# A recurrence of 2048 steps: all gates by tanh, the state made by a scan on VectorE, and three unread matmuls of 448 columns in every step

## The chip, the cores and the metric

One core of one Trainium2 chip runs the kernel. The metric is the time on the device in microseconds (us), as the median of several executions. The engines are TensorE (PE in the profile, with its weight loads as PEld), VectorE (DVE), ScalarE (ACT), GpSimd (POOL) and SyncE (SP).

## What is computed

The input is x (2048 rows of 128) and an adjacency matrix. Four layers are added to x, one after the other: a masked graph attention, a feed-forward layer with a choice among 8 experts, a second graph attention, and a recurrent cell over the 2048 rows. The change is in the last of them:

```
xi, xg, xo = x @ U_i + b_i, x @ U_c + b_c, x @ U_o + b_o
def step(h, c):                 # once for each of the 2048 rows, h and c of 128 elements
    i = sigmoid(xi_t + h @ V_i)
    g = tanh(xg_t + h @ V_c)
    o = sigmoid(xo_t + h @ V_o)
    c_new = h * c + i * g
    h_new = o * tanh(c_new)
```

A gate f is in the reference too, but no output depends on it, and the kernel leaves it out. Every step needs h of the step before.

## The kernel before, in words

The kernel is one program, written engine by engine, with every wait on a semaphore written out by hand. Each engine executes its list in order. The first 528 us are the three layers ahead of the recurrence, and the normalisation and transposes of the recurrence's input.

In the recurrence the 128 elements of h and c lie on the 128 partitions, so that every operation of ACT and DVE has one to three elements in each partition. The parts of the gates that come from x are made for 64 steps at once: `gate_biases` (line 479) and `gate_inputs` (line 484) fill 64 columns of one PSUM bank for each gate, three banks for the current 64 steps and three for the next 64; the fills for the next half are issued in steps 2 to 7 of the current one, behind the step's own matmuls. The sum for a step is then completed in its column.

The product of h with V is split for precision. V is held as two 16-bit parts (`Vparts`), which multiply a rounded h, and a third, `Vlow`, which multiplies the remainder of h. So each gate has three matmuls of one column and there are nine in a step (lines 500 and 504). TensorE waits on `h_ready` for the rounded h, and at the third matmul on `low_ready` for the remainder.

A step, engine by engine:

- TensorE: three matmuls for i, three for g, three for o, each group followed by its own semaphore (`i_summed`, `g_summed`, `o_summed`).
- ScalarE: sigmoid of i to SBUF (line 658), tanh of g to PSUM (660), sigmoid of o twice into `Z` (662). Then the tanh of the new state in one operation (667): its input is g, its scale is i and its bias is h*c, both operands of one element per partition.
- VectorE: the negated o (987); a scan over three elements that rounds h (990, `h_ready`); a fused multiply and sum that gives the remainder of h (995, two instructions in the profile, `low_ready`); h itself (997); the new state once more, c = g*i + h*c (1000); and the product h*c for the next step (1003, `hc_ready`).

Behind the last step TensorE transposes all h back (521), VectorE adds x (1006), and SyncE stores.

Of the kernel before, what the change touches and what calls it, by code (L numbers as in the profile page):

```python
# [23 lines left out]
P = 128  # L24
# [24 lines left out]
def build_program(nc, a, out):  # L49
# [15 lines left out]
    with ExitStack() as ctx:  # L65
# [81 lines left out]
        c_, hc, sig_i = (region(SMALL + 2 * k, 2) for k in range(3))  # L147
# [4 lines left out]
        Z = region(SMALL + 24, 16, "p (q s) -> p q s", q=2)  # L152
        v_max = region(SMALL + 46, 1)
# [14 lines left out]
        def bank(k):  # L168
            return psum[:, k, :]
# [33 lines left out]
        i_summed, g_summed, o_summed = sem("i_summed"), sem("g_summed"), sem("o_summed")  # L203
        i_ready, g_ready, o_ready, tanh_ready = sem("i_ready"), sem("g_ready"), sem("o_ready"), sem("tanh_ready")
        o_negated, h_ready, low_ready = sem("o_negated"), sem("h_ready"), sem("low_ready")
# [69 lines left out]
        def _(pe):  # L275
# [197 lines left out]


            transpose_rows(3, range(2), b0=6)
# [18 lines left out]
            for t in range(N):  # L494
                    k, col, q = t // HALF % 2, t % HALF, t % 2

                    def gate_sum(gate, summed):
                        into = bank(NGATE * k + gate)[:, col:col + 1]
                        for part in range(1, -1, -1):
                            nc.tensor.matmul(into, Vparts[:, gate, part, :], h_steps[:, q, 2:3],  # L500
                                             start=False, stop=False, skip_group_check=True)
                        if gate == 0:
                            pe.wait_ge(low_ready, t + 1)
                        nc.tensor.matmul(into, Vlow[:, gate, :], h_low[:, q:q + 1],  # L504
                                         start=False, stop=True, skip_group_check=True).then_inc(summed, 1)
# [528 lines left out]
```

## Time and profile before

| | us |
|---|---|
| median of 3 executions | 2955.86 (2954.85 to 2957.86) |
| the profiled execution, its own time | 2956.47 |
| its span, first to last instruction | 2954.8 |
| PE busy (matmul) | 1386.3 (47%) |
| DVE busy | 1920.9 (65%) |
| ACT busy | 1449.6 (49%) |
| mean granted TensorE clock | 0.569 of full |

The span runs from the first to the last instruction; the execution's own time also holds what lies around it, 1.7 us here. Busy time of PE is the time that matmuls are in flight, with ends that are modelled. An engine's idle time costs nothing where another engine or a chain of waits sets the end. The clock column (PEclk) is the share of full speed that TensorE was granted: 1.00 is 2.4 GHz, 0.50 is 1.2 GHz.

### The profile page before, as it was taken

Reading aid. Unit: us, or ns where it says so; the run is one execution under the profiler, and the core shown is the slowest. Engines: PE = TensorE matmul, PEld = TensorE weight load, DVE = VectorE, ACT = ScalarE, POOL = GpSimd, SP = SyncE. Lnnn points to the kernel's source line nnn. Section 1 sums busy time; section 2 is a strip of 40 time slices with the busy share of each in tenths; the row PEclk is TensorE's granted clock in tenths of the full one; section 3 lists DMA queues with packets and bytes.
Section 4 is the critical chain, followed back from the end, with each engine's and each line's share of the span. In section 5 each row is a group of like instructions: output and inputs, shape, how many; then the busy total and the mean of one; then the engine's idle time right before and its main releaser. Section 6 shows DMA issues by size and latency. Waiting matters only on the chain.

```text
span 2954.8 us, 67705 instructions
## 1 busy us (share of the span) xinstructions
PE 1386.3 (47%) x20258; PEld 998.8 (34%) x20258; DVE 1920.9 (65%) x15110; ACT 1449.6 (49%) x8446; POOL 169.7 (6%) x130
## 2 busy tenths in 40 slices
PE   4989867444444444444444444444444444444433
PEld 4434422333333333333333333333333333333322
DVE  6557788666666666666666666666666666666666
ACT  5431123455555555555555555555555555555554
POOL 0530066000000000000000000000000000000000
PEclk8999978555555555555555555555555555555555
DMA  6010000000000000000000000000000000000000
GB/s 251 1 36 1 0 0 6 2 2 2 2 1 2 1 2 2 2 2 2 2 2 2 2 2 2 2 2 2 1 2 2 2 2 2 2 2 2 2 2 16
DMA packets 12829, 26.80 MB, mean 9 GB/s; under 512 B 1971, under 2 KB 9654, under 8 KB 10422
## 3 DMA queue, kind: packets, MB, share of 16 engines
q1 hardware_dynamic: 10406, 22.02, 2.1%
q8 instruction: 157, 2.57, 0.4%
q14 instruction: 202, 1.65, 0.2%
q10 hardware_dynamic: 2064, 0.55, 0.1%
HBM read 21.52 MB, written 1.05 MB: 8 GB/s over the span
## 4 chain that ended last, share of the span: by engine, by line
ACT 43%; PE 30%; DVE 17%; issue 9%; DMA 1%; SPq 0%; POOL 0%; DVEq 0%; POOLq 0%; ACTq 0%
ACT work L667 25%; PE psum L500 15%; DVE work L990 12%; ACT work L658 12%; ACT psum L660 5%; PE psum L504 5%; PE psum L419 4%; PE psum L360 2%; PE psum L371 1%; DVE work L902 1%; DMA work<-in_adj_dram 1%; DVE FT L939 1%; PE psum L399 1%; PE psum L290 1%; DVE X L946 0%
## 5 line engine op out<-in xcount | busy, mean ns | idle before, releaser
L500 PE MATMUL psum<-work,MASK 128*128 128x1 f16 x12288 | 814.9, 169 | 1443.1 <-DVE work L990 1429.0
L500 PEld LDWEIGHTS psum<-work,MASK 128*128 128x128 f16 x12288 | 647.3, 108 | 1630.3 <-DVE work L990 1629.2
L658 ACT ACTIVATE work<-psum 128x1 f32<-128x1 f32 x2048 | 350.7, 171 | 1139.4 <-PE psum L504 1139.4
L667 ACT ACTIVATE work<-psum,work 128x2 f32<-128x2 f32 x2048 | 722.4, 353 | 2.8 <-issue 2.8
L504 PE MATMUL psum<-work,MASK 128*128 128x1 f16 x6144 | 710.7, 172 | 0.0
L987 DVE TENSOR_SCALAR work<-work 128x1 f32<-128x1 f32 x2048 | 315.5, 154 | 527.1 <-ACT work L662 527.1
L504 PEld LDWEIGHTS psum<-work,MASK 128*128 128x128 f16 x6144 | 543.2, 104 | 0.0
L990 DVE TENSOR_TENSOR_SCAN work<-work 128x3 f16<-128x3 f32 x2048 | 341.5, 167 | 279.2 <-ACT work L667 5.9
L1000 DVE SCALAR_TENSOR_TENSOR work<-psum,work 128x1 f32<-128x1 f32 x2048 | 433.4, 212 | 0.0
L1003 DVE TENSOR_TENSOR work<-work 128x1 f32<-128x1 f32 x2048 | 325.8, 159 | 70.5
L662 ACT ACTIVATE work<-psum 128x2 f32<-128x2 f32 x2048 | 354.8, 173 | 0.0
L660 ACT ACTIVATE psum<-psum 128x1 f32<-128x1 f32 x2048 | 319.5, 156 | 0.0
L997 DVE TENSOR_TENSOR work<-work 128x1 f32<-128x1 f32 x2048 | 316.4, 154 | 0.0
L995 DVE CUSTOM_DVE_ANT_0 work<-work 128x3 f32<-128x3 f32 x2048 | 315.4, 154 | 0.0
L995 DVE DVE_READ_ACCUMULATOR2_ANT work<- 128x1 f16 x2048 | 174.6, 85 | 0.0
L264 POOL TENSOR_TENSOR work<-work 128x512 f32<-128x512 f32 x112 | 161.6, 1443 | 161.5 <-ACT work L608 129.2
L608 ACT ACTIVATE work<-FT 128x512 f32<-128x512 f32 x128 | 79.9, 630 | 148.6 <-DVE FT L939 54.7
L360 PE MATMUL psum<-work 128*128 128x512 f32 x128 | 78.3, 742 | 27.7 <-ACT work L608 25.3
L818 DVE SCALAR_TENSOR_TENSOR FT<-psum,MASKT 128x512 f32<-128x512 f32 x64 | 44.0, 691 | 50.2 <-PE psum L371 35.7
L360 PE MATMUL psum<-work,F 128*128 128x512 f32 x128 | 67.8, 613 | 6.1 <-ACT work L608 5.8
L479 PE MATMUL psum<-ones,MASK 1*128 1x64 f32 x192 | 65.4, 442 | 0.0
L484 PE MATMUL psum<-FT,MASK 128*128 128x64 f32 x192 | 64.2, 438 | 0.0
(142 smaller groups left out, 1061.4 us busy)
## 6 DMA issues: line engine op xcount, KB each, us to landing
work<-in_adj_dram SPq DMA_DIRECT2D x16, 1024.0 KB, 5.0
work<-in_L_ffn_Wd_dram SPq DMA_DIRECT2D x4, 512.0 KB, 6.2
out_dram<-work SPq DMA_DIRECT2D x4, 256.0 KB, 2.4
work<-in_L_ffn_bd_dram SPq DMA_DIRECT2D x1, 512.0 KB, 6.8
W<-in_L_ffn_W_dram ACTq DMA_DIRECT2D x1, 256.0 KB, 2.8
watt<-in_L_gnn_w_att_dram ACTq DMA_DIRECT2D x2, 64.0 KB, 6.9
work<-in_L_gnn_Wq_dram SPq DMA_DIRECT2D x1, 64.0 KB, 9.3
Wfc<-in_L_gnn_W_fc_dram ACTq DMA_DIRECT2D x1, 64.0 KB, 5.5
```

What stands on the lines that cost most here:

```text
L500: nc.tensor.matmul(into, Vparts[:, gate, part, :], h_steps[:, q, 2:3], start=False, stop=False, skip_group_check=True)
L504: nc.tensor.matmul(into, Vlow[:, gate, :], h_low[:, q:q + 1], start=False, stop=True, skip_group_check=True).then_inc(summed, 1)
L658: nc.scalar.activation(sig_i[:, q], bank(NGATE * k)[:, col:col + 1], ACT.Sigmoid, scale=1.0 / SCALE_V).then_inc(i_ready, 1)
L660: nc.scalar.activation(bank(6 + t % 2)[:, 0:1], bank(NGATE * k + 1)[:, col:col + 1], ACT.Tanh, scale=1.0 / SCALE_V).then_inc(g_ready, 1)
L662: nc.scalar.activation(Z[:, t % 2, 3:8:4], bank(NGATE * k + 2)[:, col:col + 1].to_broadcast([P, 2]), ACT.Sigmoid, scale=1.0 / SCALE_V).the ...
L667: nc.scalar.activation(Z[:, t % 2, 0:3:2], bank(6 + t % 2)[:, 0:1].to_broadcast([P, 2]), ACT.Tanh, bias=hc[:, q], scale=sig_i[:, q]).then_ ...
L987: v.tensor_scalar(z[:, 5:6], z[:, 3:4], -1.0, None, ALU.mult).then_inc(o_negated, 1)
L990: v.tensor_tensor_scan(h_steps[:, 1 - t % 2, 0:3], z[:, 2:5], rounding, 1.0, ALU.mult, ALU.add).then_inc(h_ready, 1)
L995: v.tensor_tensor_reduce(h_sums, z[:, 0:3], z[:, 5:8], SCALE_L, -ROUND_H * SCALE_L, ALU.mult, ALU.add, h_low[:, r]).then_inc(low_ready, 1)
L997: v.tensor_tensor(h, z[:, 2:3], z[:, 3:4], ALU.mult).then_inc(state_ready, 1)
L1000: v.scalar_tensor_tensor(c_[:, q], bank(6 + t % 2)[:, 0:1], sig_i[:, q], hc[:, q], ALU.mult, ALU.add).then_inc(state_ready, 1)
L1003: v.tensor_tensor(hc[:, r], h, c_[:, q], ALU.mult).then_inc(hc_ready, 1)
```

## The change

Gates i and o are written by tanh: sigmoid(x) = (1 + tanh(x/2)) / 2. Their weights, inputs and biases are halved ahead of the recurrence (three more operations on VectorE), so that all three gates are plain tanh of the sum.

- TensorE now issues both rounded parts of i, both of g, then waits for `low_ready`, then the remainders of i and g with one semaphore for both (`ig_summed`), then the three matmuls of o. Behind them come three matmuls of 448 columns with a 16-bit identity as weights (`keep_busy`). They write columns 64 to 511 of a bank of the other half, which nothing reads. 28 of the same matmuls are issued ahead of the recurrence, behind the last rows of the second graph attention and ahead of the transposes for the recurrence's input. The fills for the next half are issued in steps 56 to 61 instead of 2 to 7, behind the three matmuls.
- ScalarE has three operations in a step instead of four: one tanh for i and g together (two elements, from two banks), one for o, one for the state, with a constant scale and no operand per partition.
- VectorE makes the state by a scan over two elements, c' = (tanh_i * 1 + 1) * tanh_g + 2*h*c, which is twice the state and lies in PSUM; ScalarE's tanh scales it by 0.5. VectorE also turns o's tanh into o and into -o, in two operations. The separate addition for c (1000) is gone. The steps' last product, now h times c', goes to `CADD`.

```diff
+            def keep_busy(b, times):
+
+                for part in range(times):
+                    nc.tensor.matmul(bank(b)[:, HALF:CH], identity_b[:], MASKT[:, part % NGATE, 0:CH - HALF],
+                                     start=False, stop=False, skip_group_check=True)
+
+            keep_busy(1, 28)
             transpose_rows(3, range(2), b0=6)
...
                     pe.wait_ge(h_ready, t + 1)
-                    gate_sum(0, i_summed)
-                    gate_sum(1, g_summed)
-                    gate_sum(2, o_summed)
-                    if t - col + HALF < N and col in (2, 4, 6):
-                        gate_biases(1 - k, col // 2 - 1)
-                    if t - col + HALF < N and col in (3, 5, 7):
-                        gate_inputs(1 - k, col // 2 - 1, t - col + HALF)
-            pe.wait_ge(state_ready, 2 * N)
+                    rounded(0, 1)
+                    rounded(0, 0)
+                    rounded(1, 1)
+                    rounded(1, 0)
+                    pe.wait_ge(low_ready, t + 1)
+                    remainder(0)
+                    remainder(1).then_inc(ig_summed, 1)
+                    rounded(2, 1)
+                    rounded(2, 0)
+                    remainder(2).then_inc(o_summed, 1)
+                    keep_busy(NGATE * (1 - k) + 2, NGATE)
+                    if t - col + HALF < N and col in (56, 58, 60):
+                        gate_biases(1 - k, (col - 56) // 2)
+                    if t - col + HALF < N and col in (57, 59, 61):
+                        gate_inputs(1 - k, (col - 56) // 2, t - col + HALF)
+            pe.wait_ge(state_ready, N)
...
-            nc.scalar.preload_act_table(ACT.Sigmoid)
+            nc.scalar.preload_act_table(ACT.Tanh)
             copy_ft(3, b0=6)
             for t in range(N):
-                    k, col, q = t // HALF % 2, t % HALF, slice(t % 2, t % 2 + 1)
-                    act.wait_ge(i_summed, t + 1)
-                    nc.scalar.activation(sig_i[:, q], bank(NGATE * k)[:, col:col + 1], ACT.Sigmoid, scale=1.0 / SCALE_V).then_inc(i_ready, 1)
-                    act.wait_ge(g_summed, t + 1)
-                    nc.scalar.activation(bank(6 + t % 2)[:, 0:1], bank(NGATE * k + 1)[:, col:col + 1], ACT.Tanh, scale=1.0 / SCALE_V).then_inc(g_ready, 1)
+                    k, col, q = t // HALF % 2, t % HALF, t % 2
+                    act.wait_ge(ig_summed, t + 1)
+                    nc.scalar.activation(IG[:, q, 0:2], psum[:, NGATE * k:NGATE * k + 2, col], ACT.Tanh,
+                                         scale=1.0 / SCALE_V).then_inc(ig_ready, 1)
                     act.wait_ge(o_summed, t + 1)
-                    nc.scalar.activation(Z[:, t % 2, 3:8:4], bank(NGATE * k + 2)[:, col:col + 1].to_broadcast([P, 2]),
-                                         ACT.Sigmoid, scale=1.0 / SCALE_V).then_inc(o_ready, 1)
-
-                    act.wait_ge(g_ready, t + 1)
-                    act.wait_ge(hc_ready, t + 1)
-                    nc.scalar.activation(Z[:, t % 2, 0:3:2], bank(6 + t % 2)[:, 0:1].to_broadcast([P, 2]), ACT.Tanh,
-                                         bias=hc[:, q], scale=sig_i[:, q]).then_inc(tanh_ready, 1)
+                    nc.scalar.activation(o_tanh[:, q:q + 1], bank(NGATE * k + 2)[:, col:col + 1], ACT.Tanh,
+                                         scale=1.0 / SCALE_V).then_inc(o_ready, 1)
+                    act.wait_ge(c_ready, t + 1)
+                    nc.scalar.activation(Z[:, q, 0:3:2], bank(6 + q)[:, 1:2].to_broadcast([P, 2]), ACT.Tanh,
+                                         scale=0.5).then_inc(tanh_ready, 1)
...
+            for w in (V, U, gate_bias):
+                chain.step(v.tensor_scalar(w[:, 0:NGATE:2, :], w[:, 0:NGATE:2, :], 0.5, None, ALU.mult))
...
             for t in range(N):
-                z, q, r = Z[:, t % 2, :], slice(t % 2, t % 2 + 1), slice(1 - t % 2, 2 - t % 2)
+                z, q, r = Z[:, t % 2, :], t % 2, 1 - t % 2
                 h = HH[:, t:t + 1]
+                dve.wait_ge(ig_ready, t + 1)
+                dve.wait_ge(hc_ready, t + 1)
+                v.tensor_tensor_scan(bank(6 + q)[:, 0:2], IG[:, q, 0:2], CADD[:, q, 0:2], 1.0,
+                                     ALU.mult, ALU.add).then_inc(c_ready, 1)
                 dve.wait_ge(o_ready, t + 1)
-                v.tensor_scalar(z[:, 5:6], z[:, 3:4], -1.0, None, ALU.mult).then_inc(o_negated, 1)
+                v.tensor_scalar(z[:, 3:8:4], o_tanh[:, q:q + 1].to_broadcast([P, 2]), 0.5, 0.5,
+                                ALU.mult, ALU.add).then_inc(o_halved, 1)
+                v.tensor_scalar(z[:, 5:6], o_tanh[:, q:q + 1], -0.5, -0.5, ALU.mult, ALU.add).then_inc(o_halved, 1)
 
                 dve.wait_ge(tanh_ready, t + 1)
-                v.tensor_tensor_scan(h_steps[:, 1 - t % 2, 0:3], z[:, 2:5], rounding, 1.0,
+                dve.wait_ge(o_halved, 2 * t + 2)
+                v.tensor_tensor_scan(h_steps[:, r, 0:3], z[:, 2:5], rounding, 1.0,
                                      ALU.mult, ALU.add).then_inc(h_ready, 1)
-
-                dve.wait_ge(o_negated, t + 1)
...
                 v.tensor_tensor(h, z[:, 2:3], z[:, 3:4], ALU.mult).then_inc(state_ready, 1)
-
-                dve.wait_ge(hc_ready, t + 1)
-                v.scalar_tensor_tensor(c_[:, q], bank(6 + t % 2)[:, 0:1], sig_i[:, q], hc[:, q],
-                                       ALU.mult, ALU.add).then_inc(state_ready, 1)
-                dve.wait_ge(state_ready, 2 * t + 2)
-                v.tensor_tensor(hc[:, r], h, c_[:, q], ALU.mult).then_inc(hc_ready, 1)
+                dve.wait_ge(state_ready, t + 1)
+                v.tensor_tensor(CADD[:, r, 1:2], h, bank(6 + q)[:, 1:2], ALU.mult).then_inc(hc_ready, 1)
```

## Rows read from the trace of the kernel before

**Rows 1.** The page, part 4: the chain of waits, share of the span by engine.
```profile
ACT 43%; PE 30%; DVE 17%; issue 9%; DMA 1%; SPq 0%; POOL 0%; DVEq 0%; POOLq 0%; ACTq 0%
```
**Rows 2.** Timeline of one step: start us, length us, engine, line; waits in brackets.
```profile
2000.90 0.17 DVE L990 TENSOR_TENSOR_SCAN work<-work 128x3 f16<-128x3 f32 x1
...
2001.12 0.21 PE L500 MATMUL psum<-work,MASK 128*128 128x1 f16 x2 [0.76 <-DVE work L990]
...
2001.20 0.19 PE L504 MATMUL psum<-work,MASK 128*128 128x1 f16 x1
...
2001.42 0.17 ACT L658 ACTIVATE work<-psum 128x1 f32<-128x1 f32 x1 [0.56 <-PE psum L504]
2001.50 0.16 ACT L660 ACTIVATE psum<-psum 128x1 f32<-128x1 f32 x1
...
2001.69 0.35 ACT L667 ACTIVATE work<-psum,work 128x2 f32<-128x2 f32 x1
...
2002.08 0.17 DVE L990 TENSOR_TENSOR_SCAN work<-work 128x3 f16<-128x3 f32 x1
```
**Rows 3.** Timeline: the first and the last of the 2048 scans that round h.
```profile
529.31 0.17 DVE L990 TENSOR_TENSOR_SCAN work<-work 128x3 f16<-128x3 f32 x1
...
2946.83 0.17 DVE L990 TENSOR_TENSOR_SCAN work<-work 128x3 f16<-128x3 f32 x1
```
**Rows 4.** Groups by line: count | busy us, mean ns of one | idle before.
```profile
L667 ACT ACTIVATE work<-psum,work 128x2 f32<-128x2 f32 x2048 | 722.4, 353 | 2.8 <-issue 2.8
L662 ACT ACTIVATE work<-psum 128x2 f32<-128x2 f32 x2048 | 354.8, 173 | 0.0
...
L987 DVE TENSOR_SCALAR work<-work 128x1 f32<-128x1 f32 x2048 | 315.5, 154 | 527.1 <-ACT work L662 527.1
L990 DVE TENSOR_TENSOR_SCAN work<-work 128x3 f16<-128x3 f32 x2048 | 341.5, 167 | 279.2 <-ACT work L667 5.9
L1000 DVE SCALAR_TENSOR_TENSOR work<-psum,work 128x1 f32<-128x1 f32 x2048 | 433.4, 212 | 0.0
L777 DVE TENSOR_SCALAR empty<-psum 128x4 f32<-128x4 f32 x8 | 1.2, 155 | 4.2 <-PE psum L337 4.2
```
**Rows 5.** PE by stretches: from:to, length, busy us (count), granted clock, DMA, GB/s.
```profile
1000.00:2000.00 1000.00, 403.70 (x7772) 0.50 0.01 2
39.20:43.00 3.80, 2.11 (x32) 1.00 0.94 369
412.00:415.00 3.00, 1.07 (x2) 0.99 0.00 0
415.00:418.00 3.00, 2.78 (x5) 0.50 0.00 0
520.10:528.30 8.20, 7.55 (x28) 0.50 0.00 0
```
**Rows 6.** Timeline around the recurrence: a scaling, the square root, the last transposes.
```profile
509.45 0.36 DVE L969 TENSOR_SCALAR MASK<-MASK 128x384 f32<-128x384 f32 x1
...
517.39 0.17 DVE L698 TENSOR_SCALAR var<-meanvar 128x16 f32<-128x16 f32 x1
517.60 0.22 ACT L544 ACTIVATE std<-var 128x16 f32<-128x16 f32 x1 [7.59 <-DVE var L698]
...
2947.33 3.86 PE L521 MATMUL psum<-identity,work 128*128 128x128 f32 x16 [1.03 <-DVE work L1000]
```
**Rows 7.** Timeline of the first step: the first and the ninth matmul.
```profile
528.38 0.21 PE L500 MATMUL psum<-work,MASK 128*128 128x1 f16 x2 [0.68 <-ACT FT L549]
...
528.61 0.17 PE L504 MATMUL psum<-work,MASK 128*128 128x1 f16 x1
```
**Rows 8.** Single lines: matmul durations in ns, minimum/median/maximum.
```profile
L500 PE MATMUL psum<-work,MASK x12288: 165/165/187, 528.4 to 2946.1; 128*128 128x1 f16 x199
...
L371 PE MATMUL psum<-work x192: 376/379/634, 79.7 to 188.5; 128*128 128x512 f16 x96, 128*128 x96
...
L304 PE MATMUL psum<-identity_b,MASK x256: 216/219/314, 24.6 to 77.1; 128*128 128x128 bf16 x128
```

More of the change, by code:

```diff
@@ L146, in build_program @@
         SMALL = N
-        c_, hc, sig_i = (region(SMALL + 2 * k, 2) for k in range(3))
+        o_tanh = region(SMALL, 2)
+        IG = region(SMALL + 2, 4, "p (q s) -> p q s", q=2)
         h_low = region(SMALL + 6, 1).bitcast(FP16)
@@ L202, in build_program @@
         v_split, rec_start = sem("v_split"), sem("rec_start")
-        i_summed, g_summed, o_summed = sem("i_summed"), sem("g_summed"), sem("o_summed")
-        i_ready, g_ready, o_ready, tanh_ready = sem("i_ready"), sem("g_ready"), sem("o_ready"), sem("tanh_ready")
-        o_negated, h_ready, low_ready = sem("o_negated"), sem("h_ready"), sem("low_ready")
+        ig_summed, o_summed = sem("ig_summed"), sem("o_summed")
+        ig_ready, c_ready, o_ready, tanh_ready = sem("ig_ready"), sem("c_ready"), sem("o_ready"), sem("tanh_ready")
+        o_halved, h_ready, low_ready = sem("o_halved"), sem("h_ready"), sem("low_ready")
         state_ready, hc_ready = sem("state_ready"), sem("hc_ready")
@@ L495, in _ @@
                     k, col, q = t // HALF % 2, t % HALF, t % 2
[L497 to L505, printed above, removed]
@@ L507, in _, with into @@
-                    pe.wait_ge(h_ready, t + 1)
-                    gate_sum(0, i_summed)
-                    gate_sum(1, g_summed)
-                    gate_sum(2, o_summed)
-                    if t - col + HALF < N and col in (2, 4, 6):
-                        gate_biases(1 - k, col // 2 - 1)
-                    if t - col + HALF < N and col in (3, 5, 7):
-                        gate_inputs(1 - k, col // 2 - 1, t - col + HALF)
-            pe.wait_ge(state_ready, 2 * N)
+                    def into(gate):
+                        return bank(NGATE * k + gate)[:, col:col + 1]
@@ new lines, in rounded, with remainder @@
+                    def rounded(gate, part):
+                        return nc.tensor.matmul(into(gate), Vparts[:, gate, part, :], h_steps[:, q, 2:3],
+                                                start=False, stop=False, skip_group_check=True)
+                    def remainder(gate):
+                        return nc.tensor.matmul(into(gate), Vlow[:, gate, :], h_low[:, q:q + 1],
+                                                start=False, stop=True, skip_group_check=True)
+                    pe.wait_ge(h_ready, t + 1)
@@ L979, in _ @@
             chain.step(v.tensor_copy(Z[:, :, 4:5], v_pow.unsqueeze(1).to_broadcast([P, 2, 1])))
-            v.memset(hc[:, 0:1], 0.0).then_inc(hc_ready, 1)
+            chain.step(v.memset(CADD[:, :, 0:1], 1.0))
+            v.memset(CADD[:, 0, 1:2], 0.0).then_inc(hc_ready, 1)
             v.memset(h_steps[:, 0, 2:3], 0.0).then_inc(h_ready, 1)
@@ L994, in _ @@
                 with nc.allow_low_precision(reason="summed in float32; the remainder goes to TensorE in fp16, as h's rounded part does"):
                     v.tensor_tensor_reduce(h_sums, z[:, 0:3], z[:, 5:8], SCALE_L, -ROUND_H * SCALE_L,
-                                           ALU.mult, ALU.add, h_low[:, r]).then_inc(low_ready, 1)
+                                           ALU.mult, ALU.add, h_low[:, r:r + 1]).then_inc(low_ready, 1)
                 v.tensor_tensor(h, z[:, 2:3], z[:, 3:4], ALU.mult).then_inc(state_ready, 1)
-                dve.wait_ge(hc_ready, t + 1)
```

1 line of the change is left out of this document (added).

## The prediction

> **What bounds the kernel now.** The page comes first. Its chain of waits gives ACT 43%, PE 30% and DVE 17% of the span, and 9% to issue [rows 1]. A path divided like that isn't one engine at its limit; it is a loop of dependences that passes from engine to engine. The timeline of one step shows the loop [rows 2], and the distance between the first and the last scan gives its price: (2946.83 - 529.31) / 2047 = 1.181 us a step [rows 3]. 2048 steps are 2419 us of the 2955 us span, so a nanosecond on the loop is worth 2.05 us and everything off it is worth nothing.
>
> The loop, read from [rows 2] as starts against the first matmul of the step (2001.12):
> - the third matmul, the one that waits for low_ready, starts at 0.08 (2001.20) and not at twice the spacing of the others; ACT sees i's sum at 0.30 (2001.42).
> - tanh g starts 0.08 behind sigmoid i and lasts 0.16; the tanh of the state starts at 0.57 (2001.69). i and g together cost 0.27.
> - that tanh lasts 0.353 and DVE's scan 0.167 [rows 4]; the scan starts at 0.96 (2002.08), and a step's first matmul starts 0.22 behind the scan before it (2000.90 to 2001.12), 0.053 behind its end.
> Sum 0.30 + 0.27 + 0.353 + 0.037 + 0.167 + 0.053 = 1.180. The hand-overs are thus 0.033 PE to ACT (2001.20 + 0.187 to 2001.42), 0.037 ACT to DVE, 0.053 DVE to PE. TensorE runs at half its clock through all of it, 1.2 GHz [rows 5].
>
> **The change, part by part.**
>
> *ACT.* The two activations i and g become one tanh over two PSUM elements. Its nearest row is the present o gate, also 128x2 out of PSUM: 0.173 [rows 4]. The tanh of the state loses its two per-partition operands and becomes the same shape, so 0.173 in place of 0.353. ACT's share of the loop falls from 0.27 + 0.353 = 0.623 to 0.346.
>
> *DVE.* New on the loop is the scan that makes the state, two elements: between a one-element operation, 0.154, and the three-element scan, 0.167 [rows 4]; I take 0.160. With it come one more hand-over ACT to DVE, 0.037, and one DVE to ACT. The latter isn't on today's loop; the nearest row is the variance before the square root, which ends about 0.04 before ACT starts [rows 6]; I take 0.040, range 0.03 to 0.07. Together 0.237. The scan writes to PSUM, for which no row of DVE exists. Reading PSUM costs it nothing (0.155 for four elements, against 0.154 from SBUF), while the operation that reads PSUM and a per-partition operand takes 0.212 [rows 4]; so the range is 0.154 to 0.212, and I stay near the plain row because the new scan has no per-partition operand.
> [...]
> The rest of DVE's step (two small operations for o, scan, reduction, product, c times h) is off the loop: o's tanh can start 0.083 behind the first one, its two operations on DVE end about 0.83 after the first matmul, and the last scan starts at 0.93. That cover is less than 0.1 thick. The product for the next state ends some 0.5 behind the scan of h and is asked for 0.73 behind it.
>
> *PE, the order.* i and g are now awaited together, and both wait behind four rounded parts; g's remainder is the sixth matmul, not the third. Spacing at 1.2 GHz is (528.61 - 528.38) / 8 = 0.029 [rows 7]. Unchanged in clock, the sixth would start at 0.145 and be seen 0.165 to 0.187 + 0.033 later: 0.345 to 0.365 instead of 0.30.
>
> *PE, the clock.* Three matmuls of 448 columns follow in every step. At full clock a column takes (379 - 219) / 384 = 0.417 ns (128 against 512 columns) [rows 8], so three take 0.56 us. They start behind the ninth matmul (near 0.2) and are through at about 0.8, 0.35 before the next step asks for PE. That is the cover that makes them free. Are they enough to hold the clock? Columns move in 0.56 of 1.15 us, 49%. Between 39.2 and 43.0 us, 32 transposes of 128 columns (32 x 128 x 0.417 ns = 1.71 us, 45%) held 1.00; between 412 and 415, with PE busy 36% of the time, the clock was at its end and stood at 0.50 from 415 on; and in the recurrence itself PE is "busy" 40% with single columns and stays at 0.50 [rows 5]. [...] If the clock is low, the same matmuls take 1.12 us and PE is never idle, the fullest load that a kernel can offer. So I expect the clock to start high after the 28 and to stay there.
> What does the high clock give? Isolated single-column matmuls show 187 ns and queued ones 165 at 1.2 GHz; at 2.4 the long ones leave 379 - 213 = 166 beside their columns [rows 8]. I take 0.165. The spacing lies between 0.029 (nothing gained) and half of it, 0.0145, as the weight loads would halve; I take 0.022. Then the first remainder starts at 0.088 (low_ready, at 0.08, no longer limits), the second at 0.110, and ACT sees it at 0.110 + 0.165 + 0.033 = 0.308.
> [...] No row here shows single columns at 2.4 GHz.
>
> *Sum of a step:* 0.308 + 0.173 + 0.037 + 0.160 + 0.040 + 0.173 + 0.037 + 0.167 + 0.053 = 1.148. Saved: 0.033 x 2048 = 68 us.
>
> *The ends.* Three more scalings of 256 columns on DVE before the last rows are summed: 0.36 for 384 columns [rows 6], so about 0.3 each, +1.0 us, on the path. The 28 matmuls run while DVE does the layer norm (about 513 to 520); begun at the low clock they may hold PE 0.5 us too long. Behind them PE is 7.55 of 8.2 us busy at half clock [rows 5]; at full clock 2 to 3 us go. The last transposes take 3.86 us at half clock in step with DVE [rows 6], -1. Net -2. The gate inputs of the next half now stand behind the three long matmuls in six steps of 64; at full clock their 0.25 us ends within the 0.35 us left, counted 0.
>
> The profiled execution took 2956.47 us (span 2954.8), 0.6 above the median of the runs. 2956.5 - 68 - 2 = **2886 us**, 2.4% faster.
>
> **The rivals.**
> 1. *The clock is not held* (the slower side). 49% turns out too little, and the clock goes down and up in turn. At 1.2 GHz PE itself is the bound: 0.29 for nine small matmuls, then three of 0.373, 1.41 us a step. Half the time at each level gives 1 / (0.5/1.41 + 0.5/1.148) = 1.265 us, +172: 3127 us. It decides as soon as 13% of the steps run low (0.033 / (0.229 + 0.033)). For it: one fall behind a stretch with PE 36% busy, and no stretch of this shape in the trace. Against it: 45% held.
> 2. *DVE pays for PSUM.* +0.058 on the new scan, the row with 0.212: 1.206 us, 3005 us. For it: no row of such a write; against it: reads cost nothing.
> 3. *The small matmuls gain nothing from the clock.* The sixth starts at 0.145; 1.183 us a step, 2958 us, no change.
> 4. *The change doesn't do what it says*: the long matmuls never lift the clock, 1.41 us each step, 3425 us. The clock did rise in other stages of this trace, so little chance.
>
> **How the numbers follow.** Chances: forecast 0.66, rival 1 0.12, rival 2 0.08, rival 3 0.10, rival 4 0.04. The forecast's own range is 1.130 us (spacing 0.0145, first remainder at 0.08, shortest scan) to 1.17 (spacing at 0.025, a hand-over of 0.055), 2848 to 2932. For 8 in 10 the range goes on over rivals 2 and 3 and leaves rivals 1 and 4 out: 2840 to 3010. A measurement of this kernel can tell about 0.2% from no change (6 us). Rival 3 is split over the three signs: faster 0.69, same 0.05, slower 0.26.
>
> **What would show it.** The granted clock at 1.00 from the 28 matmuls to the end; scans of h 1.148 us apart; ACT's first activation 0.31 behind the first matmul (0.36 would be rival 3); its two tanh of 2 elements at 0.173; the new scan at 0.16 (0.21 would be rival 2); the wait of PE for h about 0.3 us a step and behind the third long matmul (none left, with the clock at 0.50, would be rival 1 or 4). I am wrong if DVE's scan of h waits for its own o operations instead of ACT's tanh, or if a hand-over behind two waits costs more than one behind a single wait.

## The result: 0.9% slower, and the profile after

The kernel after takes 2984.18 us (median of 4 executions, 2982.38 to 2986.09), the kernel before in the same session 2956.86. The ratio is 1.0093, 95% interval 1.0075 to 1.011: slower, where 2.4% faster was forecast. The profiled execution of after took 2985.16, with a span of 2983.4 us and a mean granted clock of 0.977 (before: 0.569).

The page of after, parts 1 (busy time), 2 (the clock's row) and 4 (the chain of waits); [rows 1] is the chain before.
```profile
PE 2446.9 (82%) x26430; PEld 1173.6 (39%) x26430; DVE 1951.5 (65%) x17162; ACT 1031.6 (35%) x6398; POOL 169.6 (6%) x130
...
PEclk8999878999999999999999999999999999999999
...
PE 38%; DVE 28%; ACT 23%; issue 11%; DMA 1%; SPq 0%; DVEq 0%; POOL 0%; ACTq 0%; POOLq 0%
```
The clock did what was hoped: the row stands at 9 to the end. ACT's share of the chain fell from 43% to 23%; PE took 8 points more, DVE 11 and issue 2. That "issue" grew is the first hint.

Groups of after by line (count | busy us, mean ns of one | idle before).
```profile
L509 PE MATMUL psum<-work,MASK 128*128 128x1 f16 x12288 | 724.9, 166 | 409.5 <-DVE work L1014 404.9
...
L675 ACT ACTIVATE work<-psum 128x2 f32<-128x2 f32 x2048 | 352.7, 172 | 1252.3 <-PE psum L513 1252.3
...
L681 ACT ACTIVATE work<-psum 128x2 f32<-128x2 f32 x2048 | 352.8, 172 | 338.1 <-DVE psum L1005 338.1
...
L1005 DVE TENSOR_TENSOR_SCAN psum<-work 128x2 f32<-128x2 f32 x2048 | 349.3, 171 | 554.7 <-ACT work L675 551.4
...
L1014 DVE TENSOR_TENSOR_SCAN work<-work 128x3 f16<-128x3 f32 x2048 | 341.6, 167 | 235.2 <-ACT work L681 14.6
```
Against [rows 4]: ACT's two operations cost 172 ns each, as forecast; the new scan costs 171, not 160. Line 479 is the long matmul, 509 a rounded part, 513 a remainder, 1014 the scan that rounds h.

The timeline of an ordinary step of after (start us, length us), to lay beside [rows 2].
```profile
2001.74 0.17 DVE L1014 TENSOR_TENSOR_SCAN work<-work 128x3 f16<-128x3 f32 x1
...
2001.97 0.25 PE L509 MATMUL psum<-work,MASK 128*128 128x1 f16 x4
...
2002.08 0.19 PE L513 MATMUL psum<-work,MASK 128*128 128x1 f16 x2
...
2002.21 0.73 PE L479 MATMUL psum<-MASKT,identity_b 128*128 128x448 bf16 x3
...
2002.31 0.17 ACT L675 ACTIVATE work<-psum 128x2 f32<-128x2 f32 x1 [0.59 <-PE psum L513]
...
2002.51 0.17 DVE L1005 TENSOR_TENSOR_SCAN psum<-work 128x2 f32<-128x2 f32 x1 [0.27 <-ACT work L675]
```
Averaged over ordinary steps (starts to the nanosecond, from the trace), with the scan of h at 0, the first matmul starts at 0.224, the first remainder at 0.338, the ninth matmul at 0.438, ACT at 0.563, the new scan at 0.767, ACT's second tanh at 0.971, and the next scan of h at 1.175. The second matmul starts 0.039 behind the first, each further one 0.025 behind the one before it; over all nine the mean spacing is 0.027.

Then the distribution. These are the distances between the starts of the scans of h in the timelines (before: line 990), counted by length and by column of the 64-step half:
```
              mean     ordinary   longer steps
before        1.1810   1.179      16 of 1.41 to 1.43, one in 128 steps (column 72 of 128)
after         1.1958   1.1753     32 each at column 10: 1.52   23: 1.29   36: 1.36   49: 1.21   62: 1.47
                                  93 of 1.26, each behind a bias fill (columns 56, 58, 60)
                                  19 of 1.22 to 1.36, in or beside a clock of 0.50
```
The loop went from 2047 x 1.1810 to 2047 x 1.1958, +30.3 us; all outside of it went from 537.3 to 535.6, -1.7 (forecast -2). The ordinary step is 0.027 above the forecast, 56 us over 2048 steps. The longer ones add 31 us on VectorE (32 x (0.35 + 0.115 + 0.19 + 0.03 + 0.29)), 8 us behind the fills (93 x 0.085) and 3 us at the low clock. 2886 + 56 + 31 + 8 + 3 = 2984: the books close. An ordinary step is shorter than before's; the sign of the result was made by the longer ones.

How two of the five look, from the timeline of after: VectorE in a step of column 10, and in one of column 62.
```profile
1537.12 0.17 ACT L681 ACTIVATE work<-psum 128x2 f32<-128x2 f32 x1 [0.16 <-DVE psum L1005]
...
1537.66 0.17 DVE L1014 TENSOR_TENSOR_SCAN work<-work 128x3 f16<-128x3 f32 x1 [0.46 <-ACT work L681]
...
1598.27 0.15 DVE L1017 CUSTOM_DVE_ANT_0 work<-work 128x3 f32<-128x3 f32 x1
...
1598.68 0.09 DVE L1017 DVE_READ_ACCUMULATOR2_ANT work<- 128x1 f16 x1 [0.26 <-issue]
```
In the first, ACT has ended at 1537.29 and the scan that waits for it starts 0.37 later, where 0.032 is usual. In the second there is nothing to wait for at all: the profile says "issue", between the two halves of one fused operation.

The step behind a bias fill, from the same timeline.
```profile
1590.83 0.29 PEld L487 LDWEIGHTS psum<-ones,MASK 1*128 1x128 f32 x2 [0.37 <-issue]
...
1590.83 0.43 PE L487 MATMUL psum<-ones,MASK 1*128 1x64 f32 x2
...
1590.88 0.17 DVE L1014 TENSOR_TENSOR_SCAN work<-work 128x3 f16<-128x3 f32 x1
...
1591.19 0.25 PE L509 MATMUL psum<-work,MASK 128*128 128x1 f16 x4
```
No weights are loaded for 0.37 us ahead of the fill: its load starts 0.28 behind the start of the third long matmul. So the fill starts nearly as late as the scan of h, and the next step's first matmul is at 0.31 instead of 0.224 behind it.

And the clock, PE by stretches (from:to, length, busy, count, granted clock).
```profile
1990.00:1998.00 8.00, 6.29 (x75) 1.00 0.02 4
1998.50:2001.50 3.00, 3.00 (x26) 0.50 0.00 0
2002.50:2010.00 7.50, 6.24 (x75) 1.00 0.00 0
```
It is low in the first four steps. After that it falls only behind a stall of column 10, in 6 of the 32 cases: 0.5 to 2.9 us behind the end of the stalled step it is at 0.50 for 3.4 us, and then back at 1.00.

### The profile page after: what moved, and what is told of

It reads as the page before. It is cut to its first block, busy times and chain, and to the rows that moved or that the text cites. A ratio compares the mean times of both kernels' runs of the same rounds, so it can differ in the third digit from the quotient of the medians.

```text
span 2983.4 us, 82101 instructions
## 1 busy us (share of the span) xinstructions
PE 2446.9 (82%) x26430; PEld 1173.6 (39%) x26430; DVE 1951.5 (65%) x17162; ACT 1031.6 (35%) x6398; POOL 169.6 (6%) x130
## 4 chain that ended last, share of the span: by engine, by line
PE 38%; DVE 28%; ACT 23%; issue 11%; DMA 1%; SPq 0%; DVEq 0%; POOL 0%; ACTq 0%; POOLq 0%
PE psum L509 17%; DVE psum L1005 11%; ACT work L681 11%; ACT work L675 11%; DVE work L1014 11%; PE psum L513 5%; PE psum L479 5%; PE psum L421 4%; PE psum L362 2%; PE psum L373 1%; PE psum L487 1%; DVE work L916 1%; DVE FT L953 1%; PE psum L492 1%; DMA work<-in_adj_dram 1%
## 5 line engine op out<-in xcount | busy, mean ns | idle before, releaser
L479 PE MATMUL psum<-MASKT,identity_b 128*128 128x448 bf16 x6172 | 1508.1, 352 | 0.0
L509 PE MATMUL psum<-work,MASK 128*128 128x1 f16 x12288 | 724.9, 166 | 409.5 <-DVE work L1014 404.9
L509 PEld LDWEIGHTS psum<-work,MASK 128*128 128x128 f16 x12288 | 546.4, 96 | 1245.4 <-DVE work L1014 1237.6
L675 ACT ACTIVATE work<-psum 128x2 f32<-128x2 f32 x2048 | 352.7, 172 | 1252.3 <-PE psum L513 1252.3
L1005 DVE TENSOR_TENSOR_SCAN psum<-work 128x2 f32<-128x2 f32 x2048 | 349.3, 171 | 554.7 <-ACT work L675 551.4
L513 PE MATMUL psum<-work,MASK 128*128 128x1 f16 x6144 | 539.2, 163 | 4.5 <-DVE work L1017 0.6
L479 PEld LDWEIGHTS psum<-MASKT,identity_b 128*128 128x128 bf16 x6172 | 446.9, 96 | 195.4 <-issue 5.9
L681 ACT ACTIVATE work<-psum 128x2 f32<-128x2 f32 x2048 | 352.8, 172 | 338.1 <-DVE psum L1005 338.1
L513 PEld LDWEIGHTS psum<-work,MASK 128*128 128x128 f16 x6144 | 401.6, 96 | 7.3 <-DVE work L1017 7.3
L1021 DVE TENSOR_TENSOR work<-work,psum 128x1 f32<-128x1 f32 x2048 | 316.7, 155 | 76.9 <-DVE work L1019 7.3
L1008 DVE TENSOR_SCALAR work<-work 128x2 f32<-128x2 f32 x2048 | 338.3, 165 | 0.0
L1019 DVE TENSOR_TENSOR work<-work 128x1 f32<-128x1 f32 x2048 | 315.7, 154 | 0.0
L1010 DVE TENSOR_SCALAR work<-work 128x1 f32<-128x1 f32 x2048 | 301.9, 147 | 0.7
```

The lines of the kernel that those rows point to most:

```text
L479: nc.tensor.matmul(bank(b)[:, HALF:CH], identity_b[:], MASKT[:, part % NGATE, 0:CH - HALF], start=False, stop=False, skip_group_check=True)
L509: return nc.tensor.matmul(into(gate), Vparts[:, gate, part, :], h_steps[:, q, 2:3], start=False, stop=False, skip_group_check=True)
L513: return nc.tensor.matmul(into(gate), Vlow[:, gate, :], h_low[:, q:q + 1], start=False, stop=True, skip_group_check=True)
L675: nc.scalar.activation(IG[:, q, 0:2], psum[:, NGATE * k:NGATE * k + 2, col], ACT.Tanh, scale=1.0 / SCALE_V).then_inc(ig_ready, 1)
L681: nc.scalar.activation(Z[:, q, 0:3:2], bank(6 + q)[:, 1:2].to_broadcast([P, 2]), ACT.Tanh, scale=0.5).then_inc(tanh_ready, 1)
L1005: v.tensor_tensor_scan(bank(6 + q)[:, 0:2], IG[:, q, 0:2], CADD[:, q, 0:2], 1.0, ALU.mult, ALU.add).then_inc(c_ready, 1)
```

## The experiments

Theory A for the five stalls: VectorE's list of instructions comes in pieces of 128, and what the border of two pieces costs depends on which instruction it meets. A step of after takes ten entries of the list, the eight in the timeline and the second wait of each of the two operations that now wait for two semaphores. The trace of after holds each second wait as a record of its own, here those of the scan of h (line 1004 has as many for the new scan):
```profile
L1013 DVEq EVENT_SEMAPHORE  x2048: 21/21/21, 528.3 to 2976.1; - x187
```
The 128 is measured in two ways. Two runs below, e12 and e4, differ by two memsets in each of the 2048 steps, and the DMA queue that carries instructions moves 218 packets in the one and 186 in the other: 4096 entries more, 32 packets more, 128 entries to a packet. And in the trace of after the entries that start late in the five columns are apart by multiples of 128 entries, in all 160 cases: 64 x 10 = 640 = 5 x 128 gives five borders in 64 steps, 12.8 steps apart, as the columns 10, 23, 36, 49 and 62 are. What such a border costs was the author's estimate from the five lengths, and the runs test it. The rivals were stalls due to the long matmuls, to the amount of work on VectorE, or to the two-way wait as such. All times here are medians, and the ratios are to runs of the kernel before that were taken beside them (medians 2957.6 to 2958.5).

**One instruction ahead of the loop.**
```diff
+            v.memset(v_inv, 0.0)
             v.memset(CADD[:, 0, 1:2], 0.0).then_inc(hc_ready, 1)
```


> The changed kernel with one memset more on VectorE ahead of the recurrence, nothing else. Theory A (VectorE's instruction stream comes in blocks of 128 instructions; a step has 10 of them, so the block borders fall five times in 64 steps, always on every second of the ten places, and each border holds the stream for some 0.35 us unless VectorE idles there): one instruction more moves all borders to the other five places. The 32 long steps of 1.52, the 32 of 1.46 and the 32 of 1.36 us disappear at columns 10, 62 and 36 and others come at other columns; total 8 to 20 us faster than the changed kernel, about 2970 us. Theory B (the long steps come from a fixed event of the chip or from TensorE's stream, which keep_busy lengthened from 18 to 24 instructions a step): the long steps stay at columns 10, 36 and 62, total unchanged at 2984 us.

Measured: 2975.8 us, ratio 1.0062 (1.0045 to 1.0079), 8 us less than after for one operation more. The stalls of columns 10 and 36 are gone, as expected; the one at 62, which should have gone too, is 1.50, and 23 and 49 are now 1.32 and 1.36. Each border now meets the neighbouring entry of the list (128 of the entries that start late are still multiples of 128 entries apart). The time depends on where the list is cut: borders, not work.

**Without the long matmuls.**
```diff
-            keep_busy(1, 28)
...
-                    keep_busy(NGATE * (1 - k) + 2, NGATE)
```


> The changed kernel without the three matmuls of 448 columns and without the 28 ahead; all else as in the change. The clock stays at 0.50. Theory A (the clock shortens only the tail of an isolated short matmul, 187 to 165 ns, and not the spacing of the six): the plain step is 1.1745 + 0.022 = 1.197 us; 45 us more, less some 8 us for the fills that no longer queue behind the long matmuls and 2 for low-clock steps: about 3015 us. Rival (the clock gives nothing on the loop): plain step 1.175, about 2975 us. Second rival (the clock gave all that was forecast, and the new chain is worse than thought): plain step 1.21 or more, 3045 us.

Measured: 3012.2 us, 1.0189 (1.0172 to 1.0206), clock 0.567. All five stalls stand at the same columns with the same lengths (1.54, 1.29, 1.37, 1.21, 1.49), so the long matmuls don't make them; the steps behind a bias fill are ordinary here, so those they do make.

The timeline of an ordinary step of this kernel, at half the clock.
```profile
2010.04 0.17 DVE L1012 TENSOR_TENSOR_SCAN work<-work 128x3 f16<-128x3 f32 x1
...
2010.26 0.27 PE L508 MATMUL psum<-work,MASK 128*128 128x1 f16 x4 [0.79 <-DVE work L1012]
...
2010.39 0.19 PE L512 MATMUL psum<-work,MASK 128*128 128x1 f16 x2
...
2010.62 0.17 ACT L673 ACTIVATE work<-psum 128x2 f32<-128x2 f32 x1 [0.61 <-PE psum L512]
```
ACT starts at 0.581 where it is 0.563 at full clock, and the ordinary step is 1.194 instead of 1.175: 19 ns are all that the high clock gives this chain.

**The long matmuls alone, on the kernel before** (28 ahead, three in each step behind o's group; the chain of before).
```diff
                     gate_sum(2, o_summed)
+                    keep_busy(NGATE * (1 - k) + 2, NGATE)
```


> The kernel before with only the long matmuls added: 28 ahead of the recurrence and three behind o's matmuls in every step. Theory A (as above): the third matmul still starts at 0.08 behind low_ready, its tail is 22 ns shorter, plain step 1.179 - 0.022 = 1.157 us; less 45 us, plus some 8 for the fills behind the long matmuls: about 2918 us, faster than both kernels. Rival (clock gives nothing on the loop): 2960 us. Second rival (the long matmuls delay the next step's first ones): over 2970 us.

Measured: 2941.0 us, 0.9952 (0.9936 to 0.9969). This half of the change is a gain of 17 us. Its timeline:
```profile
2011.44 0.17 DVE L998 TENSOR_TENSOR_SCAN work<-work 128x3 f16<-128x3 f32 x1
...
2011.67 0.20 PE L507 MATMUL psum<-work,MASK 128*128 128x1 f16 x2 [0.18 <-DVE work L998]
...
2011.96 0.17 ACT L666 ACTIVATE work<-psum 128x1 f32<-128x1 f32 x1 [0.55 <-PE psum L511]
...
2012.61 0.17 DVE L998 TENSOR_TENSOR_SCAN work<-work 128x3 f16<-128x3 f32 x1
```
ACT sees i's sum 0.516 behind the scan instead of 0.523 (means over ordinary steps), and the step is 1.168 instead of 1.179 (1.157 expected, 2918 us). An isolated matmul is in flight for 177 ns at clock 1.00 (e3) instead of 186 at 0.50 (before): 9 ns less.

With these two the change splits into its halves:
```
                     without long matmuls    with them
chain of before      2957.6                  2941.0      -17
chain of after       3012.2                  2984.2      -28
                     +55                     +43
```
The new chain, its stalls included (31 us), costs 43 to 55 us, whichever clock it runs at.

**Two single waits.** The two pairs of waits on VectorE become one each, on a semaphore that both producers count up; nothing else differs, and a step has eight instructions.
```diff
-                dve.wait_ge(ig_ready, t + 1)
-                dve.wait_ge(hc_ready, t + 1)
+                dve.wait_ge(ig_ready, 2 * t + 2)
...
-                dve.wait_ge(tanh_ready, t + 1)
-                dve.wait_ge(o_halved, 2 * t + 2)
+                dve.wait_ge(tanh_ready, 3 * t + 3)
```


> The changed kernel with VectorE's two double waits each made a single one (both producers count up one semaphore: ig_ready to 2t+2, tanh_ready to 3t+3). Theory A (a second wait is an instruction of its own in VectorE's stream): 8 instructions a step, so all block borders fall on one place of the step, once in 16 steps, 128 in all. Where VectorE idles for them: about 2955 us; where it does not, 128 x 0.2 to 0.35, up to 3000 us. The long steps come exactly every 16 steps. Theory B (long steps have nothing to do with VectorE's instruction count): the pattern of five in 64 steps stays, 2984 us. If a second wait costs time by itself, the plain step of 1.1745 us gets shorter by up to 0.03 us, 60 us in all.

Measured: 2955.0 us, 0.9989 (0.9979 to 0.9998). All five stalls are gone; only the 93 steps behind the fills and the start are long. The 29 us against after are about what the stalls add up to (31). Of VectorE's waits (idle us, count, longest), two of after and then one of this kernel:
```profile
DVE work L1014 <- ACT work L681: 14.6, 32, 0.5
DVE work L1017 <- issue: 7.7, 32, 0.3
```
```profile
DVE psum L1004 <- ACT work L675: 553.1, 2048, 3.0
```
After has 32 waits of up to 0.5 us at the scan of h and 32 at issue; this kernel has neither row.

**The same, its borders moved.** Six chained memsets ahead of the loop should put the borders of e4's list on the worst instructions.
```diff
+            for _ in range(6):
+                chain.step(v.memset(v_inv, 0.0))
             v.memset(CADD[:, 0, 1:2], 0.0).then_inc(ig_ready, 1)
```


> The kernel with the single waits (2955 us) and six memsets more on VectorE ahead of the recurrence. Theory A (blocks of 128 instructions, 8 instructions a step, so all 128 borders lie on one place): counted from the borders seen in the changed kernel, six more move the border from the scan of h to the second half of the fused multiply and sum, where a border cost 0.30 us: 128 long steps of 1.46 us, one in 16 exactly, about 2955 + 38 = 2993 us. Rival (with single waits no border costs anything, wherever it lies; the cost was one of double waits): 2956 us.

Measured: 2949.7 us, 0.9969 (0.9958 to 0.998), and not one stall. Theory A in its first form, a border costs wherever it meets the path, falls. What is left is A2: it costs only where the list holds a double wait. (This kernel is 5 us faster than the one before it; its ordinary step is 1.1750 against 1.1768, 4 us in all. Why was not found.)

**Ten instructions without a double wait.** e4 with two memsets in each step that nothing reads, to tell the number of instructions in a step from its double waits.
```diff
+                v.memset(spare[:, 0:1], 0.0)
+                v.memset(spare[:, 1:2], 0.0)
```


> The kernel with the single waits (2955 us, no long steps but the fills') and two memsets a step on VectorE in the time in which it idles: again ten instructions a step, but none of them a wait by itself. Theory A1 (what counts is the number of instructions, hence of block borders): five borders in 64 steps come back at other places, some of them with 1.3 to 1.5 us steps; 2965 to 2985 us. [...]

By A2, as it stands above, there should be no stall, since no double wait is in the list. Measured: 2949.9 us, 0.997 (0.9959 to 0.9981), no stall. The DMA queue that carries instructions, over the whole span (packets, MB, share): this kernel, which has the same row as after, then e4.
```profile
q14 instruction: 218, 1.79, 0.2%
```
```profile
q14 instruction: 186, 1.52, 0.2%
```
The 2 x 2048 memsets more took 32 packets more, so a packet holds 128 entries. The same queue between 1000 and 2000 us: the kernel after and this one have the same row, then e4.
```profile
q14 instruction: 86, 0.70, 0.2%
```
```profile
q14 instruction: 73, 0.60, 0.2%
```
At 128 entries in a packet, 86 packets in the 836 steps of after are 86 x 128 / 836 = 13.2 in a step, ten of VectorE and three of ScalarE; 73 in 847 steps are 11.0, eight and three. So the second waits do take places in the list, and the borders of this kernel fall as often as in after, but cost nothing.

**One double wait of the two**, filled up to ten with a memset.
```diff
-                dve.wait_ge(ig_ready, t + 1)
-                dve.wait_ge(hc_ready, t + 1)
+                dve.wait_ge(ig_ready, 2 * t + 2)
...
+                v.memset(spare[:, 0:1], 0.0)
```


> As the one before, ten instructions a step on VectorE, of which one is the separate wait of the second double wait (tanh_ready and o_halved), kept as in the change; the first double wait is made single and a memset fills its place. Theory A1: the borders fall as in the changed kernel or nearly so, long steps of 1.46 and 1.52 at their columns; 2965 to 2985 us. Theory A2: only the border at that wait costs, 32 x 0.35 = 11 us: about 2966 us.

Measured: 2968.4 us, 1.0039 (1.0024 to 1.0054). Two stalls in 64 steps are back, 1.50 at column 11 and 1.30 at 62, together 14 us; some 5 us more are steps at a clock of 0.50 behind the first. The timeline of the first:
```profile
1526.98 0.17 DVE L1014 TENSOR_TENSOR_SCAN work<-work 128x3 f16<-128x3 f32 x1
...
1527.40 0.17 DVE L1017 CUSTOM_DVE_ANT_0 work<-work 128x3 f32<-128x3 f32 x1 [0.25 <-issue]
...
1528.48 0.17 DVE L1014 TENSOR_TENSOR_SCAN work<-work 128x3 f16<-128x3 f32 x1
```
The stall is right behind the operation with the double wait, at issue; that of column 62 is two entries further on. The expectation had one costly border of the five, not two. With 0, 1 and 2 double waits and ten instructions each, the time is 2949.9, 2968.4 and 2984.2: A2 holds.

A count in the traces says the same. Number VectorE's entries in order, the second waits included: in after the entry that starts late (0.11 to 0.36 us) has the remainder 7 by 128 in all 160 cases. In e13 the entries with that remainder are of five kinds, 32 each: the two on the path start 0.34 to 0.36 us late, the memset, off the path, 0.15 to 0.17, the other two on time. In e4 the entries with that remainder are the scan of h every time, in e6 the second half of the fused operation, in e12 five different ones, and none of them starts more than 0.02 us late. So the borders are there in all of these kernels, and the double waits decide whether they cost.

**The 16 long steps of the kernel before.** VectorE has no double wait there, but ScalarE has one: the tanh of the state waits for `g_ready` and `hc_ready`. A step from the trace of before in which it stalls, and the DMA row between 1000 and 2000 us:
```profile
1673.08 0.17 ACT L662 ACTIVATE work<-psum 128x2 f32<-128x2 f32 x1
...
1673.42 0.35 ACT L667 ACTIVATE work<-psum,work 128x2 f32<-128x2 f32 x1 [0.17 <-issue]
```
```profile
q14 instruction: 80, 0.66, 0.2%
```
The tanh starts 0.34 behind the operation ahead of it instead of 0.11. 80 packets in 847 steps are 12.1 entries in a step, seven of VectorE and five of ScalarE, the second wait among them; 128 steps are then 5 x 128 entries of ScalarE. All 16 stalls are at this tanh, right behind its second wait, and at the same remainder by 128, 0.24 to 0.25 us late; the other 64 of ScalarE's entries with that remainder in the loop are on time. VectorE's seven borders in the same 128 steps cost nothing that the trace shows. So A2 holds on a second engine, and the 16 steps are not a border of VectorE, as e8's expectation has it. No run made this wait single.

**The fills, first try.** e4 with the fills spread over the half (biases at columns 16, 32, 48, inputs at 24, 40, 56) and one long matmul fewer beside the inputs; then the same on the kernel before with the long matmuls.
```diff
-                    keep_busy(NGATE * (1 - k) + 2, NGATE)
-                    if t - col + HALF < N and col in (56, 58, 60):
+                    keep_busy(NGATE * (1 - k) + 2, NGATE - (t - col + HALF < N and col in (24, 40, 56)))
+                    if t - col + HALF < N and col in (16, 32, 48):
```


> The kernel with the single waits, the fills for the next half at columns 16, 32, 48 (biases) and 24, 40, 56 (inputs), and two long matmuls instead of three in the steps of the inputs. Theory (the 95 steps of 1.26 us are the input fills behind three long matmuls, which reach past the next h): they fall to the plain 1.177 us, 8 us less: 2947 us, and the clock holds since the thinner steps stand alone. Rival (the fill itself, not its queue, costs): 2955 us. If the clock falls behind a thinner step, steps of 1.36 us follow in twos and threes: over 2960 us.

> The kernel before with the long matmuls (2941 us) and the same change of the fills. Theory: 92 steps of 1.26 us fall to 1.168, 8 us less: about 2933 us, the best of all so far; 16 steps of 1.40 us stay (a block border in VectorE's stream, seven instructions a step). Rival: 2941 us.

Measured: 2948.7 us, 0.9971 (0.996 to 0.9981), and 2938.2 us, 0.9929 (0.9916 to 0.9942). The steps of 1.26 are all still there and have moved to columns 16, 32 and 48: it is the bias fill that is late, and room was made beside the wrong one.

**The fills, second try.** The long matmul is left out beside the bias fill, again on both chains.
```diff
-                    keep_busy(NGATE * (1 - k) + 2, NGATE - (t - col + HALF < N and col in (24, 40, 56)))
+                    keep_busy(NGATE * (1 - k) + 2, NGATE - (t - col + HALF < N and col in (16, 32, 48)))
```


> The kernel with the single waits and the spread fills (2949 us), with the thinner step now where the bias fill stands (columns 16, 32, 48) and three long matmuls again with the input fill. The trace showed that the long step is the one behind a bias fill: its weight load starts only when the third long matmul has drained, 1.12 us behind the scan, and its matmuls last past the next h. Theory: with two long matmuls it starts 0.19 us earlier and ends in time; 94 steps of 1.26 fall to 1.175, 8 us less than 2949: about 2941 us. Rival (the bias fill is late for another reason than the drain): 2949 us.

> The kernel before with the long matmuls and spread fills (2938 us), thinner in the steps of the bias fills. Theory: 92 steps of 1.26 fall to 1.168: about 2930 us, the best version so far. Rival: 2938 us.

Measured: 2943.2 us, 0.9946 (0.9932 to 0.996), and 2930.3 us, 0.9905 (0.989 to 0.992). The timeline of a bias step of the first:
```profile
1524.88 0.25 PE L509 MATMUL psum<-work,MASK 128*128 128x1 f16 x4 [0.21 <-DVE work L1012]
...
1525.12 0.54 PE L479 MATMUL psum<-MASKT,identity_b 128*128 128x448 bf16 x2
...
1525.58 0.43 PE L487 MATMUL psum<-ones,MASK 1*128 1x64 f32 x2
...
1526.05 0.25 PE L509 MATMUL psum<-work,MASK 128*128 128x1 f16 x4
```
The fill's first load still starts 0.28 us behind the start of the last long matmul, as in after, but 0.93 behind the scan of h where it was 1.12, and so in time. In both kernels that is 0.07 ahead of the modelled end of the long matmul, so that it has drained, as the expectation has it, is not shown. The next step's first matmul comes 1.17 behind that of the bias step, an ordinary distance. No step of 1.26 is left in either kernel. The second one keeps the chain of before and beats both kernels: 0.95% faster than before, 1.8% faster than after.

**Two matmuls fewer ahead of the tanh.** e4 without the smaller rounded part of i and of g (a part of the product h with V that is left out), to price TensorE's stretch.
```diff
-                    rounded(0, 1)
                     rounded(0, 0)
-                    rounded(1, 1)
                     rounded(1, 0)
```


> The kernel with the single waits, and without the two lower rounded parts of i and g (this leaves a part of h @ V out, the gates are less exact), so that four matmuls instead of six stand ahead of the tanh of i and g. Theory (the spacing of 0.027 us, and not low_ready, sets the start of the remainders): the first remainder moves from 0.116 behind the first matmul to 0.08, where low_ready holds it; 0.036 us a step less, 74 us: about 2881 us. Rival (low_ready or the hand-over behind its wait sets it): no change, 2955 us. Had the spacing been the 0.022 of the prediction, the six would end 0.025 us earlier than they do.

Measured: 2902.8 us, 0.9806 (0.9787 to 0.9826), ordinary step 1.153 against 1.177 (2881 us expected). The timeline:
```profile
2010.79 0.17 DVE L1010 TENSOR_TENSOR_SCAN work<-work 128x3 f16<-128x3 f32 x1
...
2011.01 0.20 PE L509 MATMUL psum<-work,MASK 128*128 128x1 f16 x2 [0.21 <-DVE work L1010]
2011.09 0.20 PE L513 MATMUL psum<-work,MASK 128*128 128x1 f16 x2
...
2011.33 0.17 ACT L673 ACTIVATE work<-psum 128x2 f32<-128x2 f32 x1 [0.57 <-PE psum L513]
```
The first remainder starts 0.08 behind the first matmul, where low_ready holds it, 36 ns earlier as expected. But it is now an isolated matmul, and the second remainder starts 39 ns behind it instead of 25, so ACT starts only 22 ns earlier. The four rounded parts ahead of the tanh are thus on the path.

## Why the prediction was wrong

Two steps of it failed: the spacing of the single-column matmuls at full clock, a term that was taken too small (item 4), and the second waits, whose cost at the borders of VectorE's list was not in the sum at all (item 7). The first used up the saving, the second made the sign. By its own steps:

1. *ACT, 0.346 in place of 0.623.* Right: 172 ns for each.
2. *DVE's new scan 0.160.* Measured 0.171, 22 us over the kernel; it lay inside the range given, and rival 2 (0.212) didn't occur. Reading PSUM costs nothing that shows here either: line 1021, which reads the state out of PSUM, takes 155 ns, and 1019, which doesn't, 154.
3. *Hand-overs.* DVE to ACT 0.034 (0.040), ACT to DVE 0.032 (0.037, twice): 16 ns better than forecast. DVE to PE is 0.057 (0.053).
4. *PE, the order and the spacing.* The term that failed among the sizes. "I take 0.022" lay between half of 0.029 and nothing gained; measured are 0.039 to the second matmul and 0.025 for each further one. The weight loads didn't halve either: they take 96 ns each, against 104 and 108 before. The first remainder starts at 0.114 and the second at 0.139, not 0.110, and ACT sees the sum at 0.339, not 0.308: 31 ns, nearly the whole expected saving of 33. The 0.025 at the slow end of the forecast's own range has no row of before behind it, where the clock was 0.50 from 1000 to 2000 us; after is the run that shows it, at 1.00 and from the third matmul on. Rival 3, "the small matmuls gain nothing from the clock", was close to the truth (a mean spacing of 0.029 to 0.027), at 0.10.
5. *PE, the clock.* Right: with the three long matmuls in every step it was held (0.977 over the span), and rivals 1 and 4 fell. The long matmuls start 0.188 us apart at a granted clock of 1.00 and 0.373 at 0.50 (448 columns: 2.4 and 1.2 in a ns). What it gives was overrated: 19 ns a step (1.194 to 1.175).
6. *"Counted 0": the fills behind the long matmuls.* Wrong step: the input fills fit, but the bias fills, not weighed there, do not. 8 us.
7. *Not in the sum at all: the added second waits.* The prediction looked at what they wait for and counted 0.1 of cover, which held: ordinary steps show the scan of h on time. It closed with "if a hand-over behind two waits costs more", but that isn't the mechanism either: in 59 of 64 steps no cost of the double waits shows, and in five the step is 0.03 to 0.35 us longer, at a border of VectorE's list. 31 us, by far the costliest omission, and the one that made the sign: e4, with the same work and single waits, is 2955, level with before.
8. *The ends, -2.* Right: -1.7.

Of the 98 us between 2886 and 2984, items 1 to 4 are 56 (-0.002 + 0.011 - 0.016 + 0.004 + 0.031 = 0.028 a step, 0.027 measured), item 7 is 31, item 6 is 8 and the low-clock steps are 3.

Two sums of the prediction are off. With the scan at 0.212, rival 2 is 1.200 us a step and not 1.206, as the forecast has 0.160 in it. A spacing of 0.025 and a hand-over of 0.055 give 1.178, not 1.17, so the forecast's own range should have ended near 2948. That 2984 lies inside the wide range, 2840 to 3010, is luck: it went that high for rivals 2 and 3, and the 31 us of stalls belong to neither.

Why there was so little to gain: the new chain takes 0.277 off ACT, and gives back 0.171 + 0.065 for the scan and its two hand-overs, and TensorE's sixth matmul (0.339 to ACT) for its third (0.30). 0.277 - 0.236 - 0.039 = 0.002 (1.179 to 1.175 measured), and the 0.339 has the high clock in it already. The change trades one long operation for two short ones and a longer queue ahead of them; what the clock gives can be had without that (e3, e11).

Open: what happens in an engine at a border, and why it takes a double wait a few entries ahead of it; the 5 us between e4 and e6; whether a single wait on ScalarE would remove the 16 steps of 1.4 from the kernel before (and from e3 and e11), which was not tried.

## What to carry to other kernels

Count the second waits that a loop adds to an engine's list, on every engine: let two producers count up one semaphore, so that each operation waits once, and look at the distribution of step lengths, not the mean, before a slower loop is put down to its operations. In a chain of single-column matmuls, count those ahead of the consumer: here two fewer gave 23 ns a step, and twice the clock 19. Busy work that lifts the clock is worth trying by itself, with room made for the fills behind it (e11, 0.95% here).

## What the runs showed of the hardware that was not expected

- The border stalls: with double waits in VectorE's list, steps longer by 0.03 to 0.35 us at borders that come every 128 entries (remainder 7 by 128 in all 160 cases of after; 32 packets for 4096 entries between e4 and e12); none in three kernels with single waits and eight or ten entries in a step (e4, e6, e12). ScalarE of the kernel before, with a double wait, has one of 0.24 us in 128 steps. One memset ahead of the loop moved a kernel of 2984 us by 8.
- Single-column matmuls hardly follow the clock: behind an isolated one the next starts 48 ns later at clock 0.50 (e2) and 39 at 1.00 (after), each further one 27 and 25 ns; an isolated one is in flight for 186 and 177 ns.
- The weight load of the bias fill (one partition, f32) starts 0.28 us behind the start of the third long matmul in all 93 cases of after, and all 93 such steps are long. That of the input fill (128 partitions, f32) starts within 0.01 of the third in all 93: in the next step at 1591.81, 0.18 ahead of its matmul at 1591.99, while by the modelled ends the long ones are still in flight.
- The clock falls behind some stalls of VectorE. Behind 6 of the 32 steps of 1.52 us in after the granted clock is 0.50 for 3.4 us, two or three steps, some of them 1.36 long; behind the shorter ones it never is. In e4, without the stalls, only the two steps at the start are of that kind.
